# Row maxima of both images of a guard in one VectorE operation over two banks

**Trace summary.** The page is one execution under the profiler, slowest core; times in us unless marked ns, Lnnn a source line. Parts: engine busy times, 40 slices in busy tenths (PEclk is TensorE's granted clock), DMA queues, the critical chain, the costliest instruction groups (busy, mean ns, idle before and its releaser), DMA issues.

```text
span 1240.7 us, 38471 instructions; the slowest of 8 cores (1234.9 to 1240.7 us)
## 1 busy us (share of the span) xinstructions
PE 1101.4 (89%) x16954; PEld 534.9 (43%) x16954; DVE 990.5 (80%) x1444; ACT 788.3 (64%) x1218; POOL 317.3 (26%) x211
## 2 busy tenths in 40 slices
PE   4889999899999999999999999999898999357883
PEld 2453535444454535353535363535354545122331
DVE  6357888888889888888888888888888888685843
ACT  1537576676767676758585757676766667246666
POOL 5112223232323231304050403222232320201435
PEclk8889999999999999999999999999999999678997
DMA  3001000101010101010101001010000000279996
GB/s 95 3 2 38 3 36 33 36 20 54 3 70 3 70 3 70 3 71 2 71 3 62 11 36 36 37 36 36 36 37 36 26 12 38 78 163 200 277 292 182
DMA packets 41743, 72.06 MB, mean 58 GB/s; under 512 B 8728, under 2 KB 35232, under 8 KB 37610
## 3 DMA queue, kind: packets, MB, share of 16 engines
q1 hardware_dynamic: 35074, 44.59, 13.2%
q10 hardware_dynamic: 3176, 16.81, 3.3%
q0 software_dynamic: 3328, 8.20, 2.1%
HBM read 34.84 MB, written 33.62 MB: 55 GB/s over the span
## 4 chain that ended last, share of the span: by engine, by line
PE 68%; DVE 18%; issue 4%; DMA 3%; SPq 3%; ACT 3%; POOL 1%; ACTq 0%; DVEq 0%; POOLq 0%
PE ps L648 10%; PE ps L732 9%; PE ps L719 9%; PE ps L627 6%; PE ps L614 5%; PE ps L663 4%; DVE mx L1165 4%; PE ps L580 4%; PE ps L551 4%; PE ps L507 3%; PE ps L564 3%; DVE f L1183 3%; PE ps L586 3%; PE ps L515 3%; PE ps L523 3%
## 5 line engine op out<-in xcount | busy, mean ns | idle before, releaser
L417 POOL TENSOR_TENSOR rstd<-var,half_neg 128x32 f32<-128x32 f32 x32 | 201.3, 6289 | 794.9 <-DVE var L1144 794.9
L947 ACT ACTIVATE rows_in<-ps 128x512 f32<-128x512 f32 x256 | 132.2, 603 | 113.7 <-PE ps L627 113.6
L993 ACT ACTIVATE rows_in<-ps,hidden 128x512 f32<-128x512 f32 x256 | 155.7, 687 | 71.7 <-PE ps L719 71.7
L1165 DVE TENSOR_REDUCE mx<-ps 128x8 bf16<-128x512 f32 x256 | 162.7, 683 | 42.7 <-PE ps L586 42.7
L1183 DVE SCALAR_TENSOR_TENSOR f<-x,channels,f 128x1024 f32<-128x1024 f32 x128 | 163.0, 1281 | 10.5 <-ACT f L967 4.9
L1183 DVE SCALAR_TENSOR_TENSOR rows_in<-rows_in,channels 128x1024 f32<-128x1024 f32 x128 | 164.0, 1281 | 6.3
L719 PE MATMUL ps<-z,w 64*128 64x512 f32 x512 | 134.2, 634 | 9.7 <-DVE z L1237 8.7
L875 ACT ACTIVATE rows_in<-ps,vecs,qmask 128x512 f32<-128x512 f32 x128 | 99.5, 777 | 66.5 <-PE ps L551 65.6
L648 PEld LDWEIGHTS ps<-rows_in,v 128*64 128x64 f32 x4096 | 124.6, 138 | 22.9 <-issue 22.1
L648 PE MATMUL ps<-rows_in,v 128*64 128x64 f32 x4096 | 133.5, 223 | 0.4 <-DVE z L1286 0.4
L866 ACT ACTIVATE rows_out<-ps 128x512 f32<-128x512 f32 x128 | 69.8, 602 | 86.2 <-PE ps L507 83.7
(11 more groups left out here) (194 smaller groups left out, 1571.0 us busy)
## 6 DMA issues: line engine op xcount, KB each, us to landing
rows_out<-in_x SPq DMA_DIRECT2D x16, 1024.0 KB, 5.9
rows_in<-y_scratch SPq DMA_DIRECT2D x10, 1024.0 KB, 14.2
y_scratch<-f ACTq DMA_DIRECT2D x8, 1024.0 KB, 4.2
y_scratch<-rows_in ACTq DMA_DIRECT2D x7, 1024.0 KB, 4.4
out<-rows_out SPq DMA_DIRECT2D x28, 192.0 KB
out<-rows_out POOLq DMA_DIRECT2D x28, 192.0 KB, 6.0
rows_in<-y_scratch SPq DMA_DIRECT2D x3, 896.0 KB, 15.3
rows_in<-y_scratch SPq DMA_DIRECT2D x3, 768.0 KB, 17.2
```

The source lines that it names most:

```text
L417: return tt(rstd[:], var[:], half_neg[:], ALU.pow).then_inc(S[signal], 1)
L947: actf(prob[:, o % 2, b, :], ps[:, s_bank + b, :], ACT.Exp).then_inc(S["exp_done"], 1)
L993: actf(hid[:, k % 2, j, :], ps[:, f_banks[j], :], ACT.Gelu, bias=b_1[:, j // 2:j // 2 + 1]).then_inc(S["gelu_done"], 1)
L1165: V.tensor_reduce(mx[:].rearrange("p (a c) -> p a c", c=32)[:, 2 * (j % 2):2 * (j % 2) + 2, c0:c0 + 4], ps[:, guard_bank(k, j // 2) + j % ...
```

**Old kernel.**

- median of 3 runs: 1267.52 us (1242.49 to 1363.08)
- the profiled execution: 1242.49 us, span of its slowest core 1240.7 us
- spans of the eight cores: 1234.9 to 1240.7 us, clock 0.959 to 0.968
- TensorE matmuls busy: 1101.4 us (89%)
- VectorE busy: 990.5 us (80%)
- ScalarE busy: 788.3 us (64%)
- GpSimd busy: 317.3 us (26%)
- chain that ended last: TensorE 68%, VectorE 18%, issue 4%
- the row maxima (L1165) in that chain: 4%

**Computes.**

```python
xn = _layernorm(x_hw, norm1_g, norm1_b)
...
attn = jnp.einsum('bhnd,bhmd->bhnm', q, k) * scale
attn = jax.nn.softmax(attn + bias[None], axis=-1)
out = jnp.einsum('bhnm,bhmd->bhnd', attn, v)
...
ffn = jax.nn.gelu(xn @ ffn_w1 + ffn_b1, approximate=False) @ ffn_w2 + ffn_w2_b
```

**Change tried.**

`row_max` takes a pair of heads hp instead of one bank j. It waits for both images of the guard, reduces two neighbouring banks (1024 columns) in one operation, and raises the semaphore by 2 instead of by 1. The callers follow; the order of the operations on VectorE stays, and TensorE's program with its waits is untouched.

```diff
-            def row_max(g, k, j):
-                n = 4 * k + j
-                dve.wait_ge(S["guard_mm"], 16 * g + n + 1)
-                c0 = 16 * (j // 2) + 4 * k
-                V.tensor_reduce(mx[:].rearrange("p (a c) -> p a c", c=32)[:, 2 * (j % 2):2 * (j % 2) + 2, c0:c0 + 4],
-                                ps[:, guard_bank(k, j // 2) + j % 2, :].rearrange("p (a w m) -> p a w m", a=2, w=4),
-                                AX.X, ALU.max).then_inc(S["guard_max"], 1)
+            def row_max(g, k, hp):
+
+
+                n = 4 * k + 2 * hp
+                bank = guard_bank(k, hp)
+                dve.wait_ge(S["guard_mm"], 16 * g + n + 2)
+                c0 = 16 * hp + 4 * k
+                V.tensor_reduce(mx[:].rearrange("p (a c) -> p a c", c=32)[:, :, c0:c0 + 4],
+                                ps[:, bank:bank + 2, :].rearrange("p s (a w m) -> p (s a) w m", a=2, w=4),
+                                AX.X, ALU.max).then_inc(S["guard_max"], 2)
...
-                for j in range(4):
-                    row_max(0, k, j)
+                for hp in range(2):
+                    row_max(0, k, hp)
...
-                next_max(0, 0, 1)
+                next_max(0, 0)
                 late_taps(CUT + 3, CUT + 4)
-                next_max(0, 2, 3)
-                next_max(1, 0, 1)
+                next_max(0, 1)
+                next_max(1, 0)
```

More of the change, by code:

```diff
@@ L1270, in add_ff, with next_max @@
                                     ALU.add).then_inc(S["f_ready"], 1)
-                def next_max(k, *js):
-                    for j in js if more else ():
-                        row_max(g, k, j)
+                def next_max(k, hp):
+                    if more:
+                        row_max(g, k, hp)
                 def o_chain(ins, n):
@@ L1347, in _ @@
                 late_taps(CUT + 2, CUT + 3)
-                next_max(0, 0, 1)
+                next_max(0, 0)
                 late_taps(CUT + 3, CUT + 4)
-                next_max(0, 2, 3)
-                next_max(1, 0, 1)
+                next_max(0, 1)
+                next_max(1, 0)
                 variance(second_norm(T), proj_bank)
                 late_taps(CUT + 4, HALF_TAPS)
-                next_max(1, 2, 3)
-                next_max(2, 0, 1)
-                next_max(2, 2, 3)
+                next_max(1, 1)
+                next_max(2, 0)
+                next_max(2, 1)
                 if more:
@@ L1365, in _ @@
                 apply2(0)
-                next_max(3, 0, 1)
+                next_max(3, 0)
                 apply2(1)
-                next_max(3, 2, 3)
+                next_max(3, 1)
                 last_halves(4, 6)
```

**After the run.** Change in run time: +0.5%.

With the merged reductions the kernel took 1248.74 us (median of 5 runs, 1248.14 to 1250.55), beside 1242.49 us for the kernel before. That is the median of three of its five runs: the other two, 1267.52 and 1363.08 us, were disturbed, and the ratios here leave such runs out. The ratio is 1.005, 95% interval 1.0038 to 1.0061: half a per cent slower, about 6.2 us. The profiled execution took 1249.15 us, its slowest core 1247.3 us.

A forecast was written before the change was run, and what follows sets the result against it. The prediction took the kernel to spend most of its time in sixteen tiles with TensorE nearly always busy; -1 us ahead of `up` and +2 us at the guards gave +1 us on 1242.5 us: 1243 us, range 1236 to 1260.

The forecast's parts named there:

- The operation: VectorE's row maxima: a merged reduction takes 1.22 us, 0.07 us less than a pair; 128 of them save 9 us busy time.
- the lost hand-over between banks: Guards' bias matmuls: both wait for the whole reduction, 0.15 us in about two guards of 16 tiles, counted as 2 us.
- I count half: Guard waits: of near 4 us lost if nothing hides it, half is counted, 2 us.
- The size of a guard's loss: Behind a guard's reduction: one more matmul of about 0.2 us, less 0.07 us, makes 0.15 us.
- The gain ahead of `up`: Pair at the head of the second layer's up projection: 15 tiles gain 0.07 us each, 1 us.
- The rival: Waiting guards lose the whole first half, 0.6 us, in three guards of 16 tiles: 29 us, 1271 us; over 2% slower: 0.04.

**Why the prediction was wrong.**

**The operation.** A merged reduction was forecast at 1.22 us and took 1.221 us, and VectorE's busy time with row maxima was to fall by 9 us and fell by 7.8 us. Right.

**The whole.** Forecast was +1 us on 1242.5 us, no measurable difference; the kernel became 0.5% slower, 6.2 us, interval 0.38 to 0.61%. The time lay inside the range of 1236 to 1260 us, but a measurable slowdown was not forecast.

**The step that failed** was the price of the lost hand-over between banks: 0.15 us in each of two guards of a tile, "near 4 us if nothing hides it; I count half, 2 us". The mechanism was right and is the main cause of the slowdown: TensorE gets both banks of a guard only at the end of the reduction. With the 256 separate reductions kept and only TensorE's wait made coarser in that way, the kernel already took 1.0043 times the time before (1.0030 to 1.0057), of the 1.005 of the change. Its size was wrong: what the guards lose is 0.42 us a tile, 6.3 us in 15 tiles, where 2 us were counted.

**One of two releases is hidden.** A tile has two guards whose reduction holds up TensorE's next guard. Between their two reductions VectorE also has a convolution tap to do, behind which the second reduction had to wait: it started 0.73 us after its guard's first small matmul, where 0.44 us is what a pair takes without such a wait. A later release behind the first guard disappears in this slack. With the coarser release alone, the stretch from the start of the first reduction to the end of the second took 3.69 us where it took 3.68 us before. Behind the second guard VectorE stands idle until the third guard's small matmuls, so the later release there lengthens the tile. The prediction's "I count half" gave no reason; that one of the two is hidden was luck.

**The size of a guard's loss.** For each guard that TensorE waits behind, the prediction took one more matmul of 0.2 us less the operation's 0.07 us, 0.15 us. Measured were 0.38 us from the first guard's small matmuls to the third's: 0.29 us behind the second reduction, 0.10 us ahead of the first, and nothing gained between the two (3.67 us before, 3.66 us after). Behind the second reduction's end it takes 0.68 us in place of 0.39 us until the third guard's small matmuls start: one more bias matmul, about 0.20 us, and a later start of the emptied TensorE, about 0.09 us. And the 0.07 us of the shorter operation don't arrive: it starts 0.55 us after its guard's first small matmul, where a pair starts after 0.44 us, so that the reduction ends 1.77 us after that matmul where the pair ended after 1.73 us. Of those 0.11 us the wait for both images is only 0.04 us: with that wait alone in the kernel before, the pair started after 0.48 us and the time stayed the same, ratio 0.9995 (0.9985 to 1.0004). The other 0.07 us go with the larger operation; what they are wasn't tested. The same 0.04 us net stands a third time in a tile and was not in the prediction: the third guard's reduction ends later by it, and with it starts the layer norm's transposition behind it on VectorE, on which `up` depends.

**The gain ahead of `up`.** Forecast at 0.07 us in 15 tiles, 1 us. Right in kind, too small: it comes twice, 0.07 us ahead of the second half of `up` and about as much ahead of the layer norm matmuls, 0.13 us a tile, 2 us. With the merge kept only in the 90 guards where TensorE doesn't wait behind it, the steady tile fell from 64.80 to 64.72 us (this 0.13 us less the 0.04 us ahead of the transposition), and the ratio of 0.9994 (0.9986 to 1.0003) can't be told from 1; with the merge only in the 38 where it does, it rose to 65.19 us and the kernel took 1.0068 times the time before.

**The sum, on the slowest cores.** From the first to the last copy of the maxima 979.7 us in place of 973.9 us, +5.8 us: 15 tiles of +0.29 us are 4.35 us, and the remaining 1.5 us are the clock, two tiles of +1.26 us after and one of +1.0 us before. Ahead of the first tile the same loop runs through eight guards and lost 1.15 us (14.64 us in place of 13.49 us from the first small matmuls to the transpose of the maxima); on this core the guards began 1.1 us earlier, which hid it. 0.8 us behind the last copy are not explained. On the mean of the eight cores the span grew by 6.2 us: 5.8 us between the first and the last copy and 1.1 us in the guards ahead of the first tile, 0.5 us ahead of them, and 1.2 us less behind the last copy. The last two differ by more than that between the cores of one execution.

**The clock** was not in the prediction. In the changed kernel every core had at least one tile whose `up` ran partly at 1.2 GHz, mean granted clock 0.74 over 5 us where the tile before had 1.00; in the kernel before four of the cores had one and four none. A drop cost about 1.26 us in the changed kernel and 1.0 us before. The Trainium skill, "TensorE: Matmul & The Clock Gate", section "Part 1: The HAM clock gate (the "warmup" mystery)", has the clock follow how busy TensorE has been of late. The trace agrees in so far as the drop stands behind 1.20 and 0.56 us of idle TensorE; but the neighbouring tile had the same two gaps and no drop. Why one tile drops and the next doesn't stays open, and so does whether the tile's new length as such brings more drops: the counts are of one execution of each kernel.

**The rival** of the prediction, 0.6 us lost in three guards of 16 tiles, 1271 us, pointed at the right cause with more than four times the measured loss: TensorE waits for a reduction ahead of only 34 guards, a later release costs 0.29 us and not 0.6 us, and of the two in a tile one is hidden behind VectorE's tap.

**What to carry to other kernels.**

Where two engines hand buffers back and forth and wait for each other, the length of the path through both counts, not an engine's busy time: merging two operations saved 7.8 us of busy time here and lengthened the path through two guards by 0.38 us a tile, because it also merged their signals. Before merging, look in the timeline for what the other engine starts between the two halves, and then whether the engine that waits for it has other work by which the delay is hidden: of two late releases in a tile, the one ahead of a tap was hidden and the other was paid. Where the other engine waits for neither half, as behind 90 of the 128 guards here, the merge did no harm, but its gain of 0.08 us a tile was too small to show in the kernel's time. To test such a cause, change only the count that a wait asks for and leave the operations alone.

**What the runs showed of the hardware.**

- Two reductions of 512 elements in a row take 1.29 us, four 2.48 us, though one takes 0.683 us: the next starts about 0.60 us after the one before, while that still runs. So merging two saves 0.07 us and not the 0.15 us that two separate durations (1.366 us) less 1.221 us suggest.
- A merged reduction that waits for TensorE shows its start 0.55 us after the guard's first small matmul; a pair of small ones behind the same wait shows 0.48 us. Behind another VectorE operation no such difference is seen (0.60 us after z's start in both kernels).
- An emptied TensorE loaded the next weights 0.12 us after the reduction's end (618.17 against 618.05 us); where the other bank's bias matmul had been issued before, the second bank's weights went 0.05 us after it (615.61 against 615.56 us).
- The granted clock can drop in single tiles of an otherwise periodic stretch, 3 to 18 times over the eight cores of one profiled execution of each of six kernels whose tiles differ by less than 0.5 us (64.72 to 65.19 us). There were 3 with only the wait for both images added, 4 before, 10 after and 10 with only the coarser release, 15 with the merge in the other 90 guards only, and 18 with the merge in the 38 waited-for guards only.
